# Attention and feed-forward block: the first head pair gets a bound per query group, its last quarter becomes filler, and the rotation table is built another way

### Which function is being tuned?

```python
xn = layernorm(x)                         # no gain, no shift
q, k, v = xn @ Wq, xn @ Wk, xn @ Wv       # 16 heads of 64
q, k = rope(q), rope(k)
s = softmax(causal(q @ k.T / 8)) @ v @ Wo
h = layernorm(xn) * gamma + beta
y = silu(h @ dequant(fc1) + b1)           # int32 weights, scales by groups of 128
g = silu(xn + 0.5 * (y @ dequant(fc2) + b2))
out = x + s * g
```

### What was edited?

The bound of pair 0 becomes four running bounds, one for each group of 512 queries; those of groups 0 and 1 are worked out between the tiles, that of group 2 in the lead. The fourth quarter of pair 0 (`qk0(.,3)`, `v0(6)`, `v0(7)`) becomes filler at the head of the list, and `LEAD` falls from 40 to 8 units. The cosines are 1 - 2 sin^2 of half the angle, worked out on VectorE from a second sine pass on 128 rows; the eight DMAs that spread one sine table to all partitions are gone. The evictions of the first values go from VectorE to ScalarE. The weights of pair 1 and `fc2_bias` are loaded later, the identity earlier. The row `g2` stands at 60 units of the list instead of 44. The latest step of each rotation is capped by the start of its pair.

```diff
-LEAD = 40.0
+LEAD = 8.0
...
     def front_late(self):
...
+            self.front[t].append(("raw", 0, tg))
+            self.front[t + 1].append(("raw", 1, tg))
+            self.front[t + 2].append(("v", 2 * tg, 0))
+            self.front[t + 2].append(("square", tg, 0))
+            self.front[t + 3].append(("v", 2 * tg + 1, 0))
+        for tg in range(2):
+            t = 4 * tg + 8
+            self.front[t + 1].append(("norm", tg, 0))
+            self.front[t + 2].append(("rows", tg, 0))
+            self.front[t + 3].append(("run", tg, 0))
+            self.front[t + 4].append(("stb", tg, 0))
+            self.front[t + 5].append(("negub", tg, 0))
+            self.front[t + 5].append(("rope", tg, 0))
...
-        blocks = [("v", 1, range(0, 4)), ("q", 1, None), ("q", 2, None), ("v", 1, range(4, 6)),
+        blocks = [("t", 0, 3), ("v", 0, range(6, 8)), ("q", 1, None), ("v", 1, range(0, 4)), ("q", 2, None), ("v", 1, range(4, 6)),
...
-        extra = [(0.0, 1.0, ("norm", 0, 0)), (4.0, 1.0, ("norm", 0, 1)), (9.0, 0.2, ("rows", 0)),
-                 (20.0, 0.1, ("spread", 0)), (44.0, 0.1, ("g2",))]
+        extra = [(1.0, 0.5, ("norm0", 2)), (10.0, 0.1, ("rows0", 2)), (25.0, 0.1, ("spread0", 2)),
+                 (60.0, 0.1, ("g2",))]
...
-                extra += [(at + 42, 1.0, ("norm", m, 0)), (at + 70, 1.0, ("norm", m, 1)),
-                          (at + 76, 0.2, ("rows", m)), (at + 91, 0.1, ("spread", m))]
+                extra += [(at + 42, 1.0, ("norm", m, 0)), (at + (68 if m in (1, 2, 5) else 70), 1.0, ("norm", m, 1)),
+                          (at + (73 if m in (1, 2, 5) else 76), 0.2, ("rows", m)), (at + (83 if m in (1, 2, 5) else 91), 0.1, ("spread", m))]
...
-        return 1.15 * w if m == 0 else w
+        return 1.25 * w if m == 0 else w
...
-                    sin = self.quiet(sin)
-                    cos = self.quiet(sin + 1)
+                    sin = min(self.quiet(sin), 20 * m - 3)
+                    cos = min(self.quiet(sin + 1), 20 * m - 2)
...
-                    self.due[self.quiet(max(cos + 1, 20 * (m - 1)))].append(("add", m, j))
+                    self.due[min(self.quiet(max(cos + 1, 20 * (m - 1))), 20 * m - 1)].append(("add", m, j))
...
+        self.due[1].append(("rope0", 2, 0))
         fill_to(LEAD, -1)
...
             # SyncE
-            e.dma_start(out=ang[0:96, :], in_=ang_d[:]).then_inc(d_ang, 16)
+            e.dma_start(out=ang[:], in_=ang_d[:]).then_inc(d_ang, 16)
...
+                if s == 100:
+                    e.dma_start(out=b2h[:], in_=bass.AP(b2_d, 0, [[0, 128], [1, D]])).then_inc(d_b2, 16)
...
             # GpSimd
-                if t == 12:
-                    w.wait_ge(d_x[12 % 8], 32)
-                    load_wv(1)
-                    load_wqk(1)
-                if t == 6:
-                    w.wait_ge(s_sin, 1)
-                    for r in range(0, 128, 32):
-                        k = 32 if r % 64 == 0 else 64
-                        e.dma_start(out=cos_t[r:r + 32, :], in_=wave[0:32, :]).then_inc(d_wave, 16)
-                        e.dma_start(out=sin_t[r:r + 32, :], in_=wave[k:k + 32, :]).then_inc(d_wave, 16)
...
-            exchange0(0, 3)
-            exchange0(1, 3)
+            load_wqk(1)
+            load_wv(1)
...
             # ScalarE, in the front
-                    e.activation(wave[0:96, :], ang[0:96, :], AF.Sin).then_inc(s_sin, 1)
+                    e.activation(hsin[:], ang[:], AF.Sin, scale=0.5).then_inc(s_sin2, 1)
+                    e.activation(sin_t[:], ang[:], AF.Sin).then_inc(s_sin, 1)
+                for what, a, _ in plan.front[t]:
+                    if what == "v":
+                        v0_out(a)
+                    elif what == "run":
+                        bound(a)
...
             # VectorE, in the front
+            def cosines(lo, hi, n):
+                w.at(e.tensor_mul(hsin[:, lo:hi], hsin[:, lo:hi], hsin[:, lo:hi]), s_sin2, 1).then_inc(s_tab, 1)
+                w.at(e.tensor_scalar(cos_t[:, lo:hi], hsin[:, lo:hi], -2.0, 1.0, ALU.mult, ALU.add), s_tab, n).then_inc(s_tab, 1)
...
+                if t == 8:
+                    cosines(0, S // 2, 1)
+                elif t == 9:
+                    cosines(S // 2, S, 3)
...
-                    elif what == "v":
-                        v0_out(a)
...
-            raw0(0, 3)
-            raw0(1, 3)
-            square0(3)
-            v0_out(6)
-            v0_out(7)
...
             # TensorE, in the front
+                for what, a, _ in plan.front[t]:
+                    if what == "norm":
+                        norm_first(a)
+                    elif what == "rows":
+                        rows_first(a)
+                    elif what == "stb":
+                        spread_first(a)
...
-            qk0(0, 3)
-            qk0(1, 3)
-            v0(6)
-            v0(7)
...
             # TensorE, scores
                 if s == 0:
-                    w.wait_ge(s_v0out, 8)
+                    w.wait_ge(s_v0out, 6)
+                    w.wait_ge(s_fneg, 2)
```

More of the change, by code:

```diff
@@ L71, in front_late @@
     def front_late(self):
[L73 to L89, removed]
+        self.front = [[] for t in range(NT + 3)]
+        for tg in range(3):
+            t = 4 * tg + 6
+            self.front[t].append(("raw", 0, tg))
[3 more added lines that the diff above has]
+            self.front[t + 3].append(("v", 2 * tg + 1, 0))
@@ L108, in make_order @@
             elif what == "t":
-                extra += [(at + 22, 0.5, ("norm7", m)), (at + 31, 0.1, ("rows7", m)), (at + 46, 0.1, ("spread7", m))]
-                units += [(1.0, ("q", NP - 1, j, m, fc)) for j in range(2) for fc in range(NCH)]
+                extra += [(at + 22, 0.5, (f"norm{m}", part)), (at + 31, 0.1, (f"rows{m}", part)),
+                          (at + 46, 0.1, (f"spread{m}", part))]
+                units += [(1.0, ("q", m, j, part, fc)) for j in range(2) for fc in range(NCH)]
                 at += 16
@@ L188, in place @@
                 self.sq_read[(m, j, tg)] = sq_use
-                if m == NP - 1:
+                if m == 0:
+                    if j == 1:
+                        self.due[s + 4].append(("rope0", tg, 0))
+                elif m == NP - 1:
                     if j == 1:
@@ L201, in place @@
             end(piece, s)
-            if piece[0] == "norm7" or (piece[0] == "norm" and piece != ("norm", 0, 1)):
+            if piece[0] in ("norm0", "norm", "norm7"):
                 sq_use = self.use[piece]
@@ L293, in build_nc @@
     negub7 = const("negub7", 4, F32, 4)
+    nm0 = const("nm0", 4, F32, 4)
+    run0 = const("run0", 4, F32, 4)
+    negub0 = const("negub0", 4, F32, 4)
     def region(size):
@@ L332, in build_nc @@
     ang = at("ang_sb", S, F32, RG)
-    wave = at("wave_sb", S, BF16, RG + 8192)
+    hsin = at("hsin_sb", S, F32, RG + 8192)
     g2_rep = at("g2_rep", S, BF16, RG)
@@ L360, in bound_no @@
     def bound_no(m, tg=0):
-        return m if m < NP - 1 else NP - 1 + tg
+        return tg if m == 0 else m + 3 if m < NP - 1 else NP + 2 + tg
     def dq_set(k):
@@ L386, in build_nc @@
         d_xt, d_out = sems("d_xt", 2), sems("d_out", 2)
-        s_set = sem("s_set")
+        s_set, s_sin2, s_tab = sem("s_set"), sem("s_sin2"), sem("s_tab")
+        s_fn, s_fnout, s_fr, s_fsp, s_fneg, s_run0 = (sem(n) for n in ("s_fn", "s_fnout", "s_fr", "s_fsp", "s_fneg", "s_run0"))
         s_bn, s_ag, s_lnv, s_r1, s_nb, s_xnb, s_T, s_xn = (sem(n) for n in ("s_bn", "s_ag", "s_lnv", "s_r1", "s_nb", "s_xnb", "s_T", "s_xn"))
@@ L411, in dq_load @@
                     w.wait_ge(s_T, NT)
-                    w.wait_ge(d_wave, 128)
+                    w.wait_ge(s_tab, 4)
                 elif k < N_ATT:
@@ L458, in sync_prog @@
                     load_x(t + 4)
-                if t == 10:
-                    for dst, src in ((idn_f, idn_d[:]), (gam, gam_d[:]), (bet, bet_d[:]), (b1, b1_d[:]),
-                                     (b2h, bass.AP(b2_d, 0, [[0, 128], [1, D]]))):
+                if t == 4:
+                    e.dma_start(out=idn_f[:], in_=idn_d[:]).then_inc(d_idf, 16)
+                    for dst, src in ((gam, gam_d[:]), (bet, bet_d[:]), (b1, b1_d[:])):
                         e.dma_start(out=dst[:], in_=src).then_inc(d_const, 16)
@@ L576, in gpsimd_prog @@
                     _, m, j, tg, _ = piece
-                    if m == NP - 1:
+                    if m == 0:
+                        w.wait_ge(s_evac, use("q", 0, j, tg))
+                        exchange(j, 512 * tg, 512 * (tg + 1), d_swp0[tg])
+                    elif m == NP - 1:
                         w.wait_ge(s_evac, use("q", m, j, tg))
@@ L616, in norm, with v0_out, bound @@
                                   scale=r1[:, t:t + 1]), s_nb, t + 1).then_inc(s_xnb, 1)
+            def v0_out(t2):
+                w.at(e.activation(fap(v_tm, [[VS, 2], [VW, 4], [1, DK]], offset=2 * VS * t2),
```

(156 more changed lines are left out.)

38 lines of the change are left out of this document (13 added, 25 removed).

### What does the profiler show before the change?

How to read it: one execution, slowest core, us unless ns; L and a number is a source line. 1 busy time by engine, 2 the same in 40 slices (tenths; PEclk the granted TensorE clock), 3 DMA queues, 4 the chain that set the end, 5 groups by cost and what they waited for, 6 DMA issues and landing times.

```text
span 958.1 us, 15485 instructions; the slowest of 8 cores (953.0 to 958.1 us)
## 1 busy us (share of the span) xinstructions
PE 883.5 (92%) x6494; PEld 448.7 (47%) x6494; DVE 442.2 (46%) x757; ACT 455.2 (48%) x573; POOL 78.6 (8%) x162
## 2 busy tenths in 40 slices
PE   1678889999999999978999999999999999999997
PEld 1355445455645464544444444444444444444443
DVE  3576667686767676765222221100143333433333
ACT  4863778888888888887333334433100000000000
POOL 1342021012001003200000000000000000000000
PEclk9999999999999999978999999999999999999999
DMA  9861868687657656322798778974844533542210
GB/s 220 220 138 44 254 177 216 204 215 226 204 161 199 230 183 246 135 78 68 273 282 270 239 253 258 266 197 164 223 134 134 143 115 105 162 111 80 77 55 33
DMA packets 90021, 167.44 MB, mean 175 GB/s; under 512 B 8176, under 2 KB 44800, under 8 KB 89856
## 3 DMA queue, kind: packets, MB, share of 16 engines
q1 hardware_dynamic: 77168, 148.03, 49.3%
q0 software_dynamic: 12784, 18.43, 10.2%
HBM read 130.31 MB, written 35.66 MB: 173 GB/s over the span
## 4 chain that ended last, share of the span: by engine, by line
PE 75%; ACT 10%; DVE 8%; DMA 4%; issue 2%; POOL 0%; SPq 0%; DVEq 0%; POOLq 0%
PE ps L1202 23%; PE ps L1240 23%; ACT pb L654 8%; PE ps L1031 7%; PE ps L1219 6%; PE ps L1137 5%; PE ps L990 5%; PE ps L1156 4%; DMA xbuf<-x 2%; DMA swp<-raw 1%; ACT xnb L615 1%; DVE raw L766 1%; DMA dqs<-fc_scales 1%; PE ps L1188 1%; DVE o_all L899 1%
## 5 line engine op out<-in xcount | busy, mean ns | idle before, releaser
L654 ACT ACTIVATE pb<-ps,negub 128x1024 bf16<-128x1024 f32 (+1 forms) x320 | 295.4, 983 | 64.1 <-PE ps L1137 61.5
L1202 PE MATMUL ps<-xn,w1t 128*128 128x512 bf16 x1024 | 223.8, 379 | 0.0
L674 ACT ACTIVATE yst<-ps,b 128x512 bf16<-128x512 f32 x128 | 88.0, 687 | 140.4 <-PE ps L1202 140.4
L1202 PEld LDWEIGHTS ps<-xn,w1t 128*128 128x128 bf16 x1024 | 99.5, 98 | 116.8
L680 ACT ACTIVATE tf<-tf 128x512 f32<-128x512 f32 x32 | 20.1, 630 | 257.8 <-DVE tf L960 257.8
L1031 PE MATMUL ps<-xn,wqk 128*128 128x512 bf16 x448 | 119.1, 384 | 1.2 <-DVE nm L790 0.7
L1240 PE MATMUL ps<-w2a,ybuf 128*128 128x512 bf16 x512 | 115.7, 379 | 0.0
L1137 PE MATMUL ps<-qk,qk 64*128 64x512 bf16 (+3 forms) x640 | 103.0, 365 | 11.2 <-ACT pb L654 8.6
L1240 PE MATMUL ps<-w2b,ybuf 128*128 128x512 bf16 x500 | 113.1, 379 | 0.0
L1156 PEld LDWEIGHTS ps<-v_tm,pb 128*128 128x128 bf16 x2176 | 89.5, 99 | 45.5 <-issue 17.9
L1156 PE MATMUL ps<-v_tm,pb 128*128 128x65 bf16 x2176 | 98.5, 196 | 12.2 <-DVE o_all L899 7.0
(11 more groups left out here) (100 smaller groups left out, 549.7 us busy)
## 6 DMA issues: line engine op xcount, KB each, us to landing
dqi<-fc_q SPq DMA_DIRECT2D x64, 512.0 KB, 5.9
dqs<-fc_scales SPq DMA_DIRECT2D x64, 512.0 KB, 7.2
y_spill<-yst SPq DMA_DIRECT2D x32, 512.0 KB, 3.4
ybuf<-y_spill SPq DMA_DIRECT2D x7, 2048.0 KB, 12.1
w_deq<-dqo SPq DMA_DIRECT2D x40, 256.0 KB, 5.4
xbuf<-x SPq DMA_DIRECT2D x16, 512.0 KB, 7.0
w1t<-w_deq SPq DMA_DIRECT2D x32, 256.0 KB, 4.2
xt<-x SPq DMA_DIRECT2D x16, 512.0 KB, 3.9
```

Source lines behind the costliest of these rows:

```text
L654: w.at(e.activation(fap(pbuf[n_done % 6], [[512, 2], [1, n]], offset=off), fap(ps[i], [[512, 2], [1, n]], offset=off), AF.Exp, bias=bias, ...
L674: w.at(e.activation(yst[f % 3][:, 512 * tg:512 * (tg + 1)], ring[n % 4], AF.Silu, bias=b1[:, f:f + 1]), s_fc1, n + 1).then_inc(s_silu, 1)
L1202: last = e.matmul(ring[n % 4], w1t[f % 4][:, 128 * fc:128 * (fc + 1)], xn[:, S * fc + 512 * tg:S * fc + 512 * (tg + 1)], start=(fc == 0), ...
```

### How fast was the old version?

| | |
|---|---|
| median of 3 runs | 967.89 us (965.52 to 970.74) |
| profiled execution | 959.66 us |
| its span, slowest core | 958.1 us |
| spans of the eight cores | 953.0 to 958.1 us |
| TensorE busy | 883.5 us (92%) |
| ScalarE busy | 455.2 us (48%) |
| VectorE busy | 442.2 us (46%) |

### What was predicted before the run?

The prediction took TensorE to bound the kernel, so only idle time could be won. Its terms, 2 + 4 + 3 + 1 - 2 = 8 us won, gave 960 us, with a range of 950 to 969 us.

### What happened to the run time?

The edit cost 0.78% of the run time.

The changed kernel takes 971.22 us (median of 16 runs, 969.59 us the fastest) against 964.66 us for the kernel before in the same series; the ratio is 1.0078 with a 95% interval from 1.0061 to 1.0095. It is slower by about 0.8%. The medians are over all runs and the ratios leave out the slow executions (three here, above 1040 us), so that a ratio is not quite the quotient of two medians (here 1.0068). In the profiled execution (974.37 us) the spans of the eight cores lie between 954.0 and 972.8 us, where those of the kernel before lay between 953.0 and 958.1 us. So the change did not slow every core: some end where they ended, others up to 20 us later, and the slowest sets the time.

The account below looks back on a forecast made before the run.

Parts of the forecast that it names:

- the term of 2 us for stalls at the pair boundaries: Attention: queries and keys of pairs 1 and 2 end only three or four steps before need; 2 us lost.
- The mechanism named for the slow side: Boundaries of pairs 1 to 3: late swap, rotation and bound, VectorE blocking evictions, 4 to 5 us each; slower overall 0.12.
- the 972 us given for it: Whole kernel: time forecast if stalls at the pair boundaries lose 14 us instead of 2 us.
- About 16 us less from the front's end to the first scores: Lead before attention: only 8 units and a bound stay ahead, scores start some 16 us earlier; 2 us won net.
- forecast to become 1 us shorter: Layernorm stage: V evictions move to ScalarE, 3 MB of loads leave, against sine pass, cosines, two bounds; 1 us won.
- the 14.5 us of matmuls moved into the attention: Attention: about 14.5 us of matmuls move behind the first scores, set against their earlier start.
- 4 us were to go into its idle time: Attention: moved filler fills part of the 6 us per 100 idle between steps, over 147 steps; 4 us won.
- the early int32 loads were to win 3 us: Attention: with g2 later, dequantization loads start near 70 us, removing a stall and the clock dip; about 3 us won.

### Why was the prediction wrong?

The forecast was 960 us, a gain of 8 us on the 967.89 us known then; measured was a loss of 0.8%, 971.22 us against 964.66 us.

**Main cause.** Two swaps, the small DMAs that the rotation of queries and keys needs, came late because bulk loads had been issued ahead of them on GpSimd's queue: the last swap of pair 0 (the first swap below) and the first one of pair 3 (the second). VectorE waited 5.25 and 11.32 us for them on the slowest core; since it runs in order, TensorE stood still for 5.3 and 9.8 us, and ran at half clock for some 6 us after each (granted clock 0.50). With the load of the last quarter of Wv issued eight steps later, behind the second swap, and nothing else altered, the kernel took 960.71 us (0.9972 of before); with pair 1's weights loaded in the front again, and nothing else altered, 964.86 us (1.0022); with both, 957.14 us (0.9923). That the order in the queue makes the delay is shown for the second swap: with the Wv load left in its step and issued just behind that swap instead of just ahead of it, the kernel took 963.18 us (0.9979), and the swap landed in 5.5 to 9.7 us instead of 8.9 to 20.1 us on the eight cores, though the load was in flight beside it. For the first swap it is shown that the weights ahead of it make the delay, but not whether by their place or by their bandwidth. The Trainium skill, "DMA: Bandwidth & Descriptors", section "Queues, rings and completion order", states for the queues of SyncE and ScalarE that each DMA engine consumes the descriptors of one ring in order, and that it takes turns between the queues that have work for it. On the order the traces show the same of GpSimd's queue: on core 0 the second swap was issued 2.6 us behind the load and landed with it, 18.4 to 20.1 us after its issue, where it took 7.0 to 9.6 us ahead of the load on core 3 of that other run.

How the loads came to stand there: pair 1's weights were put behind the front, where pair 0's last swap now follows 11 us later. The Wv load kept its constant, step 46, while the filler moved around it: pair 3's first projection used to end at step 36 and now ends at step 46, so that load and swap meet. The place alone does not make a stall: in the kernel before, with that load put ahead of the same swap, the load landed in 6.1 to 9.0 us instead of 12.0 to 21.4 us, the swap had 8 steps instead of 5, and the time did not change (1.0001).

**The step that failed** is the term of 2 us for stalls at the pair boundaries. The mechanism named for the slow side, swap and rotation late with VectorE blocking all else, is the one that happened. But it was priced as a matter of fewer steps, spread over three boundaries at 4 to 5 us each, and held unlikely; that the 972 us given for it lie close to the 971.22 us measured is luck. It was two stalls at one place each, made by bulk loads issued ahead on the same queue. Without them pair 0 lasts 53.2 us on core 0 and with them 61.2 us; pair 2 44.5 us and 56.4 us: 20 us on that core, not 2 us. They were not the same on every core (pair 2 took 45.1 us on the one that ended first), which is why some cores' spans did not change while the slowest grew by 20 us.

**The other terms.** About 16 us less from the front's end to the first scores was right: from the last tile's normalization to the first scores it is 5.9 us instead of 23.1 us. The front itself was forecast to become 1 us shorter and became longer: that normalization starts 4.4 us later (66.8 us against 62.4 us, medians over the cores), so that the scores start only 11.8 us earlier on core 0. Taking 2 MB of loads out of the front, one of the reasons given for the 1 us, did not show: with them put back the normalization starts at 66.5 us. The change adds to ScalarE, busy 30.8 of the 37 us from 30 to 67 us on core 0, a second sine pass (1.9 us) and six evictions of 0.59 us, 5.4 us in all; that this is the cause is argued, not tried.

Of the 14.5 us of matmuls moved into the attention, 4 us were to go into its idle time, and the early int32 loads were to win 3 us; with the 2 us for stalls the attention was to grow by 9.5 us. With both bulk loads moved, it lasts 367.0 us on core 0 from the first score to the first fc1 matmul, against 357.2 us before, 9.8 us more. The total agrees, but the runs do not separate the terms, and a third late swap, with no load ahead of it in its queue, still holds VectorE up for 5.1 us in it. The early int32 loads did remove the 2.93 us wait of their consumer. They also help to fill the DMA engines while the first swap is under way (share 0.05 before, 0.99 after, from 76 to 88 us), which the forecast did not price; alone they did no harm there, since with pair 1's weights out of the way the share was still 0.70 to 0.94 on the eight cores and VectorE did not wait.

With both loads moved the gain is 0.77% by the ratio, 6.1 us by the medians (957.14 against 963.22 us), against a forecast of 8 us. So the sum without the two stalls came near, in part by luck: the front, 5 us off, is not the only term that missed, and the others did not show one by one.

### What carries over to other kernels?

When work is reordered, list for each small DMA that a strictly ordered engine waits on what is issued ahead of it on the same queue, before and after; a load tied to a step number does not move with the work around it. An engine freed early also starts its loads early. Neither a load ahead in the queue nor busy DMA engines alone made a stall of every such swap here, so count also the steps between its issue and its use. Here all cores ran the same program and their spans spread apart by 19 us; late transfers, not late on every core, were the cause, and the slowest core set the time.

### What did the runs show of the hardware?

One and the same load of 1 MB, issued at the same step, landed after 12.0 to 21.4 us on the eight cores of the changed kernel, and after 6.1 to 9.0 us when the kernel before issued it ten steps earlier than it used to. The four SBUF-to-SBUF DMAs of a swap, issued just behind it, landed with it (18.4 to 20.1 us on core 0, 8.9 to 20.1 us over the eight cores), while issued just ahead of it they took 5.5 to 9.7 us. With no load ahead on their queue, four such DMAs took 7.9 to 9.6 us at another moment (DMA share 0.94), where they had taken 2.9 to 4.4 us in the kernel before (0.68). After 9.8 us without work TensorE came back at half its clock and stayed there for about 6 us (granted clock 0.50), and after 5.3 us without work it did the same. So a stall cost more than its wait: pair 2 took 11.9 us longer, where TensorE had waited 9.8 us.
